# A decoder layer on one core: inputs' statistics at a pass's end, queries by VectorE, weights by column blocks, an early tile plan

## The chip, the cores and the metric

The kernel runs on one core of one Trainium2 chip. The metric is device time in microseconds (us), from the launch to the end of the program. The engines are TensorE (PE, with its weight loads as PEld), VectorE (DVE), ScalarE (ACT), GpSimd (POOL) and SyncE (SP), which only issues DMAs here. Each runs its own instructions in order and waits on semaphores for the others.

## The reference

A decoder layer over 16 batches of 256 tokens with 256 features, in float32. Three blocks follow each other, each with a residual sum and a layer norm behind it:

```
x = layernorm(x + attn(x)); x = layernorm(x + xattn(ctx, x, mask)); x = layernorm(x + moe(x))

attn:  xn = LN(x); q,k,v,p,y = split(xn @ W_in.T)       # 16 heads of 32
       k = (1 - smear) * k + smear * k_prev             # k of the token before
       pos = cumsum(sigmoid(y)); mask = causal - (pos_i - pos_j)
       o = softmax(q k^T / s^2 / sqrt(32) + mask) @ v
       out = LN((silu(p) * o) @ W_out.T)
xattn: q = LN(latents) @ Wq; k,v = [LN(ctx), LN(latents)] @ Wkv   # 16 heads of 64, latents = x
       out = softmax(masked q k^T / 8) @ v @ Wout
moe:   top 2 of 8 experts by logits = x @ Wr + br, gates by softmax over the two
       y = gelu(x @ W1[e] + b1[e]) @ W2[e] + b2[e]      # 256 -> 1024 -> 256
```

## The kernel before

There are three phases with a barrier of all engines behind each. Products that need more than one pass of PE's short format are made in parts: an operand is cast to fp32r (`_hi`), the rest is `_lo`, and three matmuls hi*hi, lo*hi, hi*lo take the place of an fp32 one. As a rule ACT casts the high part and POOL subtracts for the low one; for `win_lo` it is DVE.

**Self phase** (`self_phase`, span 0 to about 666 us). One pass is one batch: 16 steps, one head each. In step i, DVE takes the scores of head i (`masked_scores`, L725 and L727), ACT the exponentials (`exps`, L484), PE transposes them into `ptb` (L895) and ACT copies `ptb` to `pt` (`take_transposed`, L490). Between these lies the work of the next batch's projections and the last batch's output. It is written down for each engine in a table `steps`, which lists what follows the head's own work in each step: on ACT `take_xt` (norm's affine part and `xn_hi`), `take_y`, `smear_k`, `high_k`, `take_q` (L512, one instruction for `q_t` and one for `q_hi` for each of four 128x256 blocks out of PSUM), `take_output`, `tanh_p`; on DVE `forget_gates` and `place_pos` (the cumulated gates), `take_k`, `x_stats`, `silu`, `half_p`, `gate`, and `out_stats`, `centred`, `residual_sum`, `residual_stats` of the batch before; on PE the projection of y (L838, fp32), chunks of k, q, p and v in parts (L847), two output projections. SP spreads q, k and the positions to `q_parts` and `k_parts` by DMA, group by group. 15 passes run in a hardware loop, the 16th is written out. Ahead of the loop the first batch's projections are made: all of the weights are loaded first (`in_weights`), then split (L468 to L469 on ACT, L632 to L633 on DVE), and DVE's first statistics come behind that.

**Cross phase** (`cross_phase`, to about 2110 us). One pass is one batch of 20 steps (16 for the heads). PE makes scores, transposes, sums of values (`values`, L1817, a pair of heads each, m = 0 to 7), outputs, and in between the projections of the next batch: `context_transposed`, `latents_transposed`, then keys and queries in 12 parts (`KQ`), and values. `scores(b + 1, 0)` is made near a pass's end; `values(b, 7)` is PE's last work of the pass, and `scores(b + 1, 1)` its first of the next. DVE's `masked_scores` (L1553) frees the scores' two banks, copies parts out of PSUM (L1532), and takes the next inputs' statistics in step 1 and norms them in step 2 (`zlat`, `zctx`, L1494). POOL makes low parts (`low_part`, L1254; `low_ox`, L1261 for `x_ox_lo`) and all three inverse roots of a pass at its start (L1232, L1234), and scatters the expert lists. ACT casts and takes the summed values (`x_ox`, L1365; `x_ox_hi`, L1366). Again 15 passes loop, and the 16th is written out. PE waits here before each pair of scores:

```
            def scores(b, i):
                m, c = divmod(i, TC)
                pe.wait_ge(score_taken.sem, score_taken.at(b, 2 * i))
```

so `scores(b, 1)` needs both `masked_scores` of head pair 0, of which units 0 and 1 are DVE's first work in a pass.

**Expert phase** (`expert_phase`). DVE works out a plan from the `counts` of tokens of each expert: `tile_base` and `tile_expert` for 39 tiles of 256 tokens (ten steps, L2284 to L2301). SP waits for it (L2043) and loads tokens, then weights; POOL gathers rows (L2159). The tiles run in a loop.

## Time and profile before

| | us |
|---|---|
| median of 3 runs | 2677.26 |
| lowest and highest | 2676.36, 2679.8 |
| the profiled execution, its own time | 2674.3 |
| its span, first to last instruction | 2672.5 |
| granted clock, mean | 0.959 of full speed |

Where the span goes: the self loop has a period of 37.84 us (one pass from 333.17 to 371.01) and the cross loop one of 86.6 (DVE's first masked scores of a pass at 1406.38 and, five passes on, at 1839.44). The profile names an instruction by its line, engine and operation, `out<-in`, with its start and duration; the brackets behind it hold the idle time of the engine ahead of it and what released it, "issue" being nothing that the profile shows. A granted clock of 1.00 is 2.4 GHz, 0.50 is 1.2 GHz.

### The profile page before, as it was taken

The page shows a single profiled execution, that of the slowest core. Times are in us where ns is not written, and L with a number is a line of the kernel's source. Part 1 is how long each engine was busy: PE and PEld are TensorE (multiplying, and loading weights), DVE is VectorE, ACT ScalarE, POOL GpSimd, SP SyncE. Part 2 cuts the span into 40 slices and gives each one's busy share as a digit, 9 for nine tenths or more (in the row PEclk, how much of TensorE's full clock was granted, in tenths as well). Part 3 has the DMA queues.
Part 4 walks back from the last instruction along what each step waited for, and adds up shares of the span by engine and source line. Part 5 has one row for each costly group of instructions (what it writes and reads, how often), then busy time and mean ns, then how long its engine had stood idle before and what let it go on. Part 6 is the DMA issues. An engine that isn't in the chain of part 4 may idle for free. (4 is left out here: it accounts for less than half of the span.)

```text
span 2672.5 us, 62026 instructions
## 1 busy us (share of the span) xinstructions
PE 2363.7 (88%) x18020; PEld 1960.6 (73%) x18020; DVE 1866.2 (70%) x5239; ACT 1760.6 (66%) x4480; POOL 1033.2 (39%) x1112
## 2 busy tenths in 40 slices
PE   5888888886799999999999999999999379999991
PEld 4676777674577777777777777777776279999990
DVE  5666766666577766876677666776686368788776
ACT  4888888885466666666566666766576256676662
POOL 3453444444443333333333334333332134444434
PEclk8999999999899999999999999999999689999995
DMA  4645554453100000000000000000000166777765
GB/s 126 175 109 116 126 130 107 111 120 80 33 10 16 17 17 1 16 17 17 3 15 16 17 9 8 16 17 17 1 16 9 65 221 226 242 235 229 240 220 197
DMA packets 160230, 224.40 MB, mean 84 GB/s; under 512 B 33873, under 2 KB 127697, under 8 KB 159569
## 3 DMA queue, kind: packets, MB, share of 16 engines
q1 hardware_dynamic: 149040, 201.88, 26.9%
q0 software_dynamic: 9664, 20.53, 2.3%
q14 instruction: 122, 0.99, 0.1%
q10 hardware_dynamic: 1376, 0.54, 0.1%
q8 instruction: 28, 0.46, 0.1%
HBM read 140.15 MB, written 24.01 MB: 61 GB/s over the span
## 5 line engine op out<-in xcount | busy, mean ns | idle before, releaser
L1358 ACT COPY x_pt<-x_ptb 128x512 f32<-128x512 f32 x512 | 272.2, 583 | 193.6 <-PE x_ptb L1800 192.9
L1553 DVE CUSTOM_DVE_ANT_0 wox<-x_score,x_mask_add 128x512 f32<-128x512 f32 x352 | 239.3, 683 | 166.5 <-PE x_score L1788 115.3
L1352 ACT ACTIVATE wox<-wox,x_low 128x512 f32<-128x512 f32 x352 | 251.8, 718 | 100.8 <-DVE x_low L1553 97.4
L1254 POOL TENSOR_TENSOR x_k_lo<-x_whole,x_k_hi 128x512 fp32r<-128x512 f32 x128 | 164.5, 1285 | 336.8 <-ACT x_k_hi L1399 335.1
L484 ACT ACTIVATE prob<-prob,low 128x128 f32<-128x128 f32 (+1 forms) x512 | 233.7, 468 | 55.3 <-DVE low L727 54.0
L1817 PE MATMUL x_av<-x_pt,x_vx 128*64 128x256 f32 x2048 | 249.3, 385 | 0.6 <-ACT x_ox_hi L1366 0.6
L1532 DVE COPY x_whole<-x_proj 128x512 f32<-128x512 f32 x192 | 130.6, 686 | 128.4 <-PE x_proj L1718 127.1
L1564 DVE TENSOR_SCALAR wox<-wox,x_rden 128x512 f32<-128x512 f32 x352 | 201.9, 615 | 0.6
L2217 ACT ACTIVATE h_t<-h_bank,b_s 128x256 f32<-128x256 f32 x312 | 130.8, 470 | 107.2 <-PE h_bank L2436 99.7
L2436 PE MATMUL h_bank<-xg_hi,w_hi 128*128 128x256 f32 x624 | 177.9, 285 | 22.1 <-DVE xg_lo L2309 20.7
L1817 PEld LDWEIGHTS x_av<-x_pt,x_vx 128*64 128x64 f32 x2048 | 135.5, 136 | 80.8 <-issue 11.8
L1800 PE MATMUL x_ptb<-ident,wox 128*128 128x128 f32 x1408 | 183.5, 273 | 9.3 <-ACT x_pt L1358 6.9
L2168 POOL DMA_INDIRECT expert_rows<-y_s,tokens x78 | 98.8, 1267 | 234.6 <-DVE y_s L2344 222.7
L1352 ACT ACTIVATE x_more_probs<-x_more_probs,x_low 128x512 f32<-128x512 f32 x160 | 114.8, 722 | 102.3 <-DVE x_low L1553 102.3
L725 DVE CUSTOM_DVE_ANT_0 prob<-score,causal 128x128 f32<-128x128 f32 x256 | 74.0, 289 | 152.3 <-PE score L887 142.0
L895 PE MATMUL ptb<-ident,prob 128*128 128x128 f32 x774 | 131.5, 280 | 54.4 <-ACT pt L490 54.3
L2436 PE MATMUL h_bank<-xg_hi,w_lo 128*128 128x256 f32 x624 | 177.3, 284 | 0.0
L2436 PE MATMUL h_bank<-xg_lo,w_hi 128*128 128x256 f32 x624 | 177.2, 284 | 0.0
L2450 PE MATMUL y_bank<-w_hi,h_hi 128*128 128x256 f32 x624 | 176.7, 283 | 0.0
L2450 PE MATMUL y_bank<-w_lo,h_hi 128*128 128x256 f32 x624 | 175.2, 281 | 0.0
L2450 PE MATMUL y_bank<-w_hi,h_lo 128*128 128x256 f32 x624 | 174.8, 280 | 0.0
L1800 PEld LDWEIGHTS x_ptb<-ident,wox 128*128 128x128 f32 x1408 | 158.1, 140 | 20.9 <-DVE wox L1564 13.4
(296 smaller groups left out, 8080.0 us busy)
## 6 DMA issues: line engine op xcount, KB each, us to landing
w_s<-w SPq DMA_DIRECT2D x156, 512.0 KB, 4.9
k_parts<-k_hi SPq DMA_DIRECT2D x128, 128.0 KB, 2.4
q_parts<-q_hi SPq DMA_DIRECT2D x128, 128.0 KB, 2.4
k_parts<-pos_parts SPq DMA_DIRECT2D x128, 64.0 KB, 2.4
k_parts<-k_lo SPq DMA_DIRECT2D x64, 128.0 KB, 2.4
q_parts<-q_lo SPq DMA_DIRECT2D x64, 128.0 KB, 2.4
w_s<-expert_rows SPq DMA_DIRECT2D x16, 512.0 KB, 5.0
b_s<-b SPq DMA_DIRECT2D x39, 128.0 KB, 3.0
```

Source lines behind the costliest of these rows:

```text
L484: ins = nc.scalar.activation(s, s, ACT.Exp, bias=low[:, u, c:c + 1], scale=-1.0, accum_out=den[:, u, c:c + 1])
L895: ins = transpose(ptb[u % 2][:, i * P:(i + 1) * P], prob[:, u % PROB_RING, i * P:(i + 1) * P], ident[:])
L1254: pool.tensor_tensor(part_of(n, q_lo, k_lo), whole_of(n), part_of(n, q_hi, k_hi).bitcast(F32), ALU.subtract).then_inc(low_ready.sem, 1)
L1352: nc.scalar.activation(slot, slot, ACT.Exp, bias=low[:, u:u + 1], scale=-1.0, accum_out=den[:, u:u + 1]).then_inc(exp_ready.sem, 1)
L1358: nc.scalar.copy(pt[:, u % PX_RING, :], ptb[u % 2][:, :]).then_inc(pt_taken[u % 2].sem, 1)
L1553: dve.tensor_tensor_reduce(prob_slot(u), score[u % 2][:, :], mask_add[:, :], -X_SCALE, 3.0e38, ALU.add, ALU.min, low[:, u:u + 1]).then_inc ...
L1564: ins = dve.tensor_scalar(slot, slot, rden[:, u:u + 1], None, ALU.mult)
L1800: ins = transpose(ptb[o][:, n * P:(n + 1) * P], prob_slot(u)[:, n * P:(n + 1) * P], ident[:])
L1817: ins = matmul(av[DH_X * o:DH_X * (o + 1), 0:S], vx[:, n, DH_X * h:DH_X * (h + 1)], pt[:, u:u + 3:2, n * P:(n + 1) * P], start=(n == 0), s ...
L2217: ins = nc.scalar.activation(h_t[m % 2][:, n, :], h_bank[m][:, n * SLOTS:(n + 1) * SLOTS], ACT.Gelu, bias=b1_s[i][:, f:f + 1])
L2436: ins = matmul(h_bank[m][:, n * SLOTS:(n + 1) * SLOTS], w[a][:, k, f * P:(f + 1) * P], xs[z][:, k, :], start=(k == 0 and a + z == 0), stop ...
L2450: ins = matmul(y_bank[i][:, c * D:(c + 1) * D], h[a][:, f, c * P:(c + 1) * P], w[z][:, f, :], start=(f == 0 and a + z == 0), stop=(f == FC ...
```

## The change

It has four parts, all in what is done when and by whom; what is computed stays the same.

1. **Start of the self phase.** DVE's first work is `x_stats(-1)`; most memsets move to POOL, between its first steps. `w_in` is loaded in column blocks, k first with y and the small ones (`first_in`), then q, p, v (`more_in`), and ACT and DVE split it block by block; the loads of `wo` move from ACT's queue to SP's. PE transposes x before its set-up matmuls and waits for each block apart.
2. **Self loop.** DVE takes the queries out of PSUM (`take_q`, steps 8 and 9), ACT only casts them (`high_q`, steps 9 and 10). ACT copies `pt` ahead of a step's other parts. The y projection is made in parts, in step 3 instead of 2, and ACT's `take_y` moves to step 4. On DVE `forget_gates`, `centred`, `place_pos`, `silu`, `residual_sum` and `residual_stats` move to later steps.
3. **Cross loop.** `input_stats` and `input_normalised` of the next batch move to steps 18 and 19 of the pass before; POOL's two roots for them move behind its last `low_ox`; the first batch's stand before the loop.
4. **Tile plan.** The ten steps stand at the end of the cross phase; SP, and no longer POOL, waits for the last scatters.

The diff, cut to these:

```diff
+            sp.dma_start(win_s[:, :, column_blocks["k"]], w_in_rows[:, :, column_blocks["k"]]).then_inc(first_in, 16)
+            sp.dma_start(col[:], cols).then_inc(first_in, 16)
+            sp.dma_start(win_y[:], w_in_rows[:, :, 4 * D_EXP:W_COLS]).then_inc(first_in, 16)
+            for block in ("q", "p", "v"):
+                sp.dma_start(win_s[:, :, column_blocks[block]], w_in_rows[:, :, column_blocks[block]]).then_inc(more_in, 16)
...
+            pool.memset(out_s[:], 0.0).then_inc(consts, 1)
             x_normalised(-1)
-            pool.wait_ge(in_weights, N_IN)
+            pool.memset(pt[:], 0.0).then_inc(consts, 1)
             low_x(-1)
+            pool.memset(prob[:], 0.0).then_inc(consts, 1)
+            pool.memset(v_a[:], 0.0).then_inc(consts, 1)
             low_k(-1)
...
+            def high_weights(block):
+
+                for k in range(KC):
+                    if block == "p":
+                        ins = nc.scalar.copy(gate_columns(win_hi, k), gate_columns_of(win_s, k))
+                    else:
+                        ins = nc.scalar.copy(win_hi[:, k, column_blocks[block]], win_s[:, k, column_blocks[block]])
+                ins.then_inc(consts_a, 1)
...
-            def take_q(b, n, i):
+            def high_q(b, n):
                 f = QP + n
-                if n == 0 and i == 0:
+                if n == 0:
                     act.wait_ge(q_split.sem, q_split.at(b - 1, 2))
-                filled(b, f)
-                m = 2 * n + i
-                for dst in (q_t, q_hi):
-                    ins = nc.scalar.activation(dst[:, m, :], proj[f % 2][:, i * S:(i + 1) * S], ACT.Identity,
-                                               bias=q_bias[:, m:m + 1], scale=q_scale[:, m:m + 1])
-                if i == 1:
-                    taken(ins, f)
+                act.wait_ge(proj_taken[f % 2].sem, proj_taken[f % 2].at(b, f // 2 + 1))
+                nc.scalar.copy(q_hi[:, 2 * n:2 * n + 2, :], q_t[:, 2 * n:2 * n + 2, :]).then_inc(q_hi_ready.sem, 1)
 
             def smear_k(b, n):
...
-            steps = {1: [take_xt], 3: [take_y], 4: [lambda b: smear_k(b, 0)], 5: [lambda b: smear_k(b, 1)], 6: [lambda b: high_k(b, 0)],
-                     7: [lambda b: high_k(b, 1), lambda b: take_q(b, 0, 0)], 8: [lambda b: take_q(b, 0, 1)], 9: [lambda b: take_q(b, 1, 0)],
-                     10: [lambda b: take_q(b, 1, 1), take_output(0)], 11: [take_output(1)], 13: [lambda b: tanh_p(b, 0)],
-                     14: [lambda b: tanh_p(b, 1)]}
...
+            steps = {1: [take_xt], 4: [take_y, lambda b: smear_k(b, 0)], 5: [lambda b: smear_k(b, 1)], 6: [lambda b: high_k(b, 0)],
+                     7: [lambda b: high_k(b, 1)], 9: [lambda b: high_q(b, 0)], 10: [lambda b: high_q(b, 1), take_output(0)],
+                     11: [take_output(1)], 13: [lambda b: tanh_p(b, 0)], 14: [lambda b: tanh_p(b, 1)]}
             outputs = {10: [take_output(0)], 11: [take_output(1)]}
 
             def one_pass(b, parts):
 
                 for i in range(HEADS):
                     exps(b, i)
+                    take_transposed(*unit(b, i - COPY_LAG))
                     for part in parts.get(i, ()):
                         part(b)
-                    take_transposed(*unit(b, i - COPY_LAG))
 
             with act.Fori(0, B - 1) as b:
...
+            def take_q(b, n):
+                f = QP + n
+                if n == 0:
+                    dve.wait_ge(q_split.sem, q_split.at(b - 1, 2))
+                filled(b, f)
+                for i in range(2):
+                    m = 2 * n + i
+                    ins = dve.tensor_scalar(q_t[:, m, :], proj[f % 2][:, i * S:(i + 1) * S],
+                                            q_scale[:, m:m + 1], q_bias[:, m:m + 1], ALU.mult, ALU.add)
+                taken(ins, f)
...
+            x_stats(-1)
+            dve.memset(one_keep[:], 1.0)
+            dve.memset(den[:], 1.0)
+            dve.wait_ge(consts, N_CONSTS)
...
+            low_weights("q")
+            forget_gates(-1)
+            low_weights("p")
+            take_k(-1, 0)
+            place_pos(-1)
+            low_weights("v")
+            take_k(-1, 1)
...
-                     4: [lambda b: one_over_sums(b, 0), forget_gates],
+                     4: [lambda b: one_over_sums(b, 0)],
                      5: [lambda b: widen(b, 0), lambda b: gate(b - 1, 3)],
-                     6: [lambda b: take_k(b, 0), lambda b: centred(b - 1)],
-                     7: [lambda b: take_k(b, 1)],
-                     8: [lambda b: one_over_sums(b, 1), silu],
-                     9: [lambda b: widen(b, 1), place_pos],
-                     10: [lambda b: x_stats(b + 1)],
-                     11: [lambda b: residual_sum(b - 1)],
-                     12: [lambda b: one_over_sums(b, 2), lambda b: residual_stats(b - 1)],
+                     6: [lambda b: take_k(b, 0), forget_gates],
+                     7: [lambda b: take_k(b, 1), lambda b: centred(b - 1)],
+                     8: [lambda b: one_over_sums(b, 1), lambda b: take_q(b, 0)],
+                     9: [lambda b: widen(b, 1), lambda b: take_q(b, 1)],
+                     10: [place_pos, lambda b: x_stats(b + 1)],
+                     11: [silu],
+                     12: [lambda b: one_over_sums(b, 2), lambda b: residual_sum(b - 1)],
                      13: [lambda b: widen(b, 2), lambda b: half_p(b, 0)],
-                     14: [lambda b: half_p(b, 1), lambda b: gate(b, 0)],
-                     15: [lambda b: gate(b, 1)]}
-            last = {**steps, 4: steps[4][:1], 6: steps[6][1:], 7: [], 9: steps[9][:1], 10: [], 13: steps[13][:1], 14: steps[14][1:]}
+                     14: [lambda b: gate(b, 0), lambda b: half_p(b, 1)],
+                     15: [lambda b: gate(b, 1), lambda b: residual_stats(b - 1)]}
+            last = {**steps, 6: [], 7: steps[7][1:], 10: [], 14: steps[14][:1]}
+            for i in (8, 9, 13):
+                last[i] = steps[i][:1]
 
             def one_pass(b, parts):
...
             def project_y(b):
                 bk_ = free(b, YP)
-                in_sbuf(b, XT)
-                full(project(bk_[0:HEADS, 0:S], lambda k: win_y[:, k, :], lambda k: xn_t[:, k, :], KC))
+                pe.wait_ge(xn_split.sem, xn_split.at(b, 1))
+                full(project_parts(bk_[0:HEADS, 0:S], lambda a, k: (win_y_hi, win_y_lo)[a][:, k, :],
+                                   lambda a, k: xn_parts[a][:, k, :]))
...
-            split_parts = {3: [k_chunks[0]], 4: k_chunks[1:3], 5: k_chunks[3:], 6: q_chunks[0:2], 7: q_chunks[2:3], 8: q_chunks[3:],
+            split_parts = {3: [inputs[1], k_chunks[0]], 4: k_chunks[1:3], 5: k_chunks[3:], 6: q_chunks[0:2], 7: q_chunks[2:3], 8: q_chunks[3:],
                            12: p_chunks[0:2], 13: p_chunks[2:], 14: v_parts[:1], 15: v_parts[1:]}
-            whole_parts = {0: inputs[:1], 2: inputs[1:2], 9: outputs[:1], 10: outputs[1:]}
+            whole_parts = {0: inputs[:1], 9: outputs[:1], 10: outputs[1:]}
 
...
+            for ln in (LN_LAT, LN_CTX):
+                reciprocal_root(0, ln)
             ox_over = {1: 2, 3: 3, 6: 4, 8: 5, 10: 6, 11: 7}
             with pool.Fori(0, B - 1) as b:
                 lows_over(b, 0)
-                for ln in LNS:
-                    reciprocal_root(b, ln)
+                reciprocal_root(b, LN_X2)
...
+                for ln in (LN_LAT, LN_CTX):
+                    reciprocal_root(b + 1, ln)
                 list_extended(b)
...
-            steps = {0: [last_values], 1: [v_part(V1, 1, 1), input_stats], 2: [input_normalised], 3: [residual_sum], 4: [v_part(V1, 3, 1), x2_of],
+            steps = {0: [last_values], 1: [v_part(V1, 1, 1)], 3: [residual_sum], 4: [v_part(V1, 3, 1), x2_of],
                      7: [part(0)], 8: [part(1), best_two], 9: [part(2)], 10: [part(3), list_places], 11: [part(4)],
                      12: [part(5), part(6)], 13: [part(7)], 14: [part(8)], 15: [part(9)], 16: [v_part(V0, 1, 0), part(10), spread_mask],
-                     17: [part(11)]}
+                     17: [part(11)], 18: [lambda b: input_stats(b + 1)], 19: [lambda b: input_normalised(b + 1)]}
...
+            input_stats(0)
+            input_normalised(0)
             dve.wait_ge(weights_split, N_WEIGHTS + 1)
             with dve.Fori(0, B - 1) as b:
...
+            def step(ins, n):
+
+                ins.then_inc(plan, 1)
+                dve.wait_ge(plan, n)
+
+            dve.wait_ge(counts_ready, 1)
+
+            step(dve.tensor_tensor(has_tile[:], counts[:].unsqueeze(2).broadcast_to([P, E, MAX_TILES]),
+                                   bound[:].unsqueeze(1).broadcast_to([P, E, MAX_TILES]), ALU.is_gt), 1)
...
-            sp.wait_ge(plan, N_PLAN)
+            sp.wait_ge(scattered.sem, scattered.at(B, scattered.per))
```

How the order moves at the places that count. **DVE at the end of the cross loop's body**, before: the last part of the keys is copied, then comes the branch (`x_whole` holds the projected part, `x_low` the row minima that `masked_scores` leaves).

```order
L1545 TENSOR_SCALAR x_mask_add<-x_mask_raw 128x256 [waits x_score_taken,x_mask_loaded]
L1530 REGISTER_ALU
L1465 REGISTER_ALU [waits x_low_ready]
L1532 COPY x_whole<-x_proj 128x512 [waits x_proj_filled]
L1661 REGISTER_ALU
L1661 COMPARE_AND_BRANCH
L1553 ISA wox,x_low<-x_score,x_mask_add 128x512 [waits x_mask_ready,x_pt_filled,x_score_filled]
```

and now, with the statistics of latents and context and their norming ahead of the branch (`x_x_raw` holds the latents):

```order
L1606 COPY x_whole<-x_proj 128x512 [waits x_proj_filled]
...
L1564 BN_AGGR x_mv<-x_stat 128x2 [waits x_half_stats0]
...
L1580 ISA [waits x_rstd_ready0]
L1568 TENSOR_SCALAR x_zlat<-x_x_raw,x_mv,x_rstd 128x256 [waits x_keys_split]
...
L1580 REGISTER_ALU [waits x_rstd_ready0]
L1568 TENSOR_SCALAR x_zctx<-x_ctx_raw,x_mv,x_rstd 128x256 [waits x_keys_split]
...
L1737 REGISTER_ALU
L1737 COMPARE_AND_BRANCH
L1627 ISA wox,x_low<-x_score,x_mask_add 128x512 [waits x_mask_ready,x_pt_filled,x_score_filled]
```

Two waits for POOL's `rstd` now stand between the last part and the next pass's first masked scores.

**POOL at the same place**, before (`x_entry_f` is the list's token number):

```order
L1254 TENSOR_TENSOR x_q_lo<-x_whole,x_q_hi 128x512 [waits x_high_ready,x_low_ready]
L1259 REGISTER_ALU
L1261 TENSOR_TENSOR x_ox_lo<-x_ox,x_ox_hi 128x256 [waits x_av_taken]
L1279 ISA
L1302 REGISTER_ALU [waits x_scattered]
L1302 COMPARE_AND_BRANCH
```

and now:

```order
L1325 TENSOR_TENSOR x_q_lo<-x_whole,x_q_hi 128x512 [waits x_high_ready,x_low_ready]
L1330 REGISTER_ALU
L1332 TENSOR_TENSOR x_ox_lo<-x_ox,x_ox_hi 128x256 [waits x_av_taken]
L1301 ISA
L1303 TENSOR_SCALAR x_var_eps<-x_mv 128x2 [waits x_stats_ready0]
L1305 TENSOR_TENSOR x_rstd<-x_var_eps,x_minus_half 128x2 [waits x_var_ready0]
L1301 REGISTER_ALU
...
L1350 ISA
L1375 REGISTER_ALU [waits scattered]
L1375 COMPARE_AND_BRANCH
```

The two roots (the second pair left out) now follow `x_ox_lo`, which waits for the values that ACT takes (`x_av_taken`).

**ACT in steps 7 and 8 of the self loop**, before:

```order
L532 CAST k_hi<-k_t 128x512 [waits proj_taken1]
L508 ISA
L476 REGISTER_ALU [waits q_split]
L512 ACTIVATE q_t<-proj,q_bias,q_scale 128x256 [waits proj_filled]
L512 ACTIVATE q_hi<-proj,q_bias,q_scale 128x256
L489 REGISTER_ALU [waits pt_filled]
L490 COPY pt<-ptb 128x384 [waits av_done]
```

and now, from step 7 to 9:

```order
L515 COPY pt<-ptb 128x384 [waits av_done]
L552 CAST k_hi<-k_t 128x512 [waits proj_taken1]
L505 REGISTER_ALU
L509 ACTIVATE prob,den<-prob,low 128x128 [waits score_taken]
L509 ACTIVATE prob,den<-prob,low 128x256
L515 COPY pt<-ptb 128x384 [waits av_done,pt_filled]
```

The copy to `pt` now stands ahead of the step's parts, and no query is taken here; one cast `q_hi<-q_t` of 128x512 each follows in steps 9 and 10.

## Rows read from the trace of the kernel before

**Rows 1.** The page, busy us of each engine (share of the span) and instructions:

```profile
PE 2363.7 (88%) x18020; PEld 1960.6 (73%) x18020; DVE 1866.2 (70%) x5239; ACT 1760.6 (66%) x4480; POOL 1033.2 (39%) x1112
```

**Rows 2.** PE's waits, 120 to 620 us (total, times, longest); one pass's window:

```profile
PE ptb L895 <- ACT pt L490: 44.7, 26, 2.3
PE proj L838 <- ACT q_hi L512: 15.6, 13, 1.2
...
333.17:371.01 37.84, 32.79 (x262) 27.41 (x260) 25.89 (x113) 31.40 (x105) 17.33 (x18) 0.95 0.52 118
```

**Rows 3.** PE's waits in the cross loop, 760 to 2000 us:

```profile
PE x_score L1788 <- DVE x_low L1553: 25.0, 52, 0.9
PE x_ptb L1800 <- ACT x_pt L1358: 6.5, 14, 0.5
```

**Rows 4.** Timelines of ACT, DVE, POOL and PE at the start: start, duration:

```profile
15.79 0.20 ACT L465 ACTIVATE smear<-smls 128x4 f32<-128x4 f32 x1 [6.39 <-DMA wo<-w_out_t]
...
23.15 0.74 DVE L645 BATCH_NORM_STATS2 stat<-x_raw 128x6 f32<-128x256 f32 x2
...
25.75 2.46 POOL L412 TENSOR_SCALAR zx<-x_raw,mv,rstd 128x256 f32<-128x256 f32 x2 [0.22 <-POOL rstd L372]
...
28.35 1.09 PE L855 MATMUL proj<-ident,zx 128*128 128x128 f32 x4 [7.12 <-POOL zx L412]
...
52.61 0.64 PE L887 MATMUL score<-k_parts,q_parts 128*128 128x256 f32 x4
```

**Rows 5.** Self loop: PE, ACT in one pass, a window, DVE's group of `p_half`:

```profile
357.96 0.55 PE L895 MATMUL ptb<-ident,prob 128*128 128x128 f32 x3 [2.27 <-ACT pt L490]
...
378.90 1.32 PE L838 MATMUL proj<-wo,x_pt 128*128 128x256 f32 x5 [1.20 <-ACT q_hi L512]
...
370.74 0.63 ACT L532 CAST k_hi<-k_t 128x512 fp32r<-128x512 f32 x1
371.24 0.59 ACT L512 ACTIVATE q_t<-proj,q_bias,q_scale 128x256 f32<-128x256 f32 x1
371.70 0.58 ACT L512 ACTIVATE q_hi<-proj,q_bias,q_scale 128x256 fp32r<-128x256 f32 x1
...
359.00:361.00 2.00, 2.00 (x8) 1.16 (x7) 0.12 (x1) 1.82 (x7) 0.95 (x2) 0.50 0.88 234
...
L693 DVE TENSOR_SCALAR p_half<-proj,bp 128x256 f32<-128x256 f32 x56 | 24.5, 479 | 10.6 <-PE proj L847 10.6
```

**Rows 6.** Timelines of DVE, PE, ACT, POOL at a boundary of cross passes:

```profile
1056.40 0.69 DVE L1532 COPY x_whole<-x_proj 128x512 f32<-128x512 f32 x1 [3.86 <-PE x_proj L1718]
1060.14 0.69 DVE L1553 CUSTOM_DVE_ANT_0 wox<-x_score,x_mask_add 128x512 f32<-128x512 f32 x1 [3.04 <-issue]
...
1061.73 1.95 PE L1817 MATMUL x_av<-x_pt,x_vx 128*64 128x256 f32 x16
1063.61 0.50 PE L1788 MATMUL x_score<-x_k_hi,x_q_hi 64*128 64x512 f32 x2
...
1064.00 0.38 ACT L1366 CAST x_ox_hi<-x_av 128x256 fp32r<-128x256 f32 x1
...
1064.55 0.74 POOL L1261 TENSOR_TENSOR x_ox_lo<-x_ox,x_ox_hi 128x256 fp32r<-128x256 f32 x1 [2.15 <-ACT x_ox_hi L1366]
1070.37 0.22 POOL L1232 TENSOR_SCALAR x_var_eps<-x_mv 128x2 f32<-128x2 f32 x1 [5.07 <-DVE x_mv L1490]
...
1071.41 0.22 POOL L1232 TENSOR_SCALAR x_var_eps<-x_mv 128x2 f32<-128x2 f32 x1
...
1074.16 0.73 DVE L1494 TENSOR_SCALAR x_zctx<-x_ctx_raw,x_mv,x_rstd 128x256 f32<-128x256 f32 x2
```

**Rows 7.** PE's timeline behind its longest idle time, first and 25th matmul:

```profile
2169.42 0.57 PE L2436 MATMUL h_bank<-xg_hi,w_hi 128*128 128x256 f32 x1 [14.88 <-DVE xg_lo L2309]
...
2174.70 0.30 PE L2436 MATMUL h_bank<-xg_hi,w_hi 128*128 128x256 f32 x1
```

**Rows 8.** SP's waits, 2085 to 2126 us:

```profile
SPq L2043 <- DVE tile_base L2301: 4.6, 1, 4.6
```

More of the change, by code:

```diff
@@ new lines, in _ @@
+            x_stats(-1)
+            dve.memset(one_keep[:], 1.0)
+            dve.memset(den[:], 1.0)
+            dve.wait_ge(consts, N_CONSTS)
+            for g in range(HPC):
+                ins = dve.tensor_copy(q_parts[3 * DH_A:P, g, :, :],
+                                      own_rows[3 * DH_A:P, g, :].unsqueeze(2).broadcast_to([P - 3 * DH_A, EC, S]))
+            ins.then_inc(consts_v, 1)
+            dve.wait_ge(first_in, N_FIRST_IN)
+            dve.wait_ge(consts_a, 2)
+            dve.tensor_scalar(unsmear[:], smear[:], -0.5, 0.5, ALU.mult, ALU.add).then_inc(consts_v, 1)
@@ new lines, in _ @@
+            low_weights("k")
+            dve.wait_ge(consts_a, 4)
+            dve.tensor_tensor(win_y_lo[:], win_y[:], win_y_hi[:].bitcast(F32), ALU.subtract).then_inc(consts_v, 1)
+            dve.memset(silu_p, 0.0)
+            dve.memset(gated_t, 0.0)
+            low_weights("q")
[5 more added lines that the diff above has]
+            take_k(-1, 1)
+            for m in range(EC):
+                rows_m = slice(DH_A * m, DH_A * (m + 1))
+                ins = dve.tensor_copy(bp[rows_m, :], bp_by_place[rows_m, :, m])
@@ L774, in _ @@
+            ins.then_inc(consts_v, 1)
+            for n in range(2):
+                take_q(-1, n)
+            dve.wait_ge(consts_v, N_BIASES - 1)
+            dve.tensor_scalar(half_bp[:], bp[:], 0.5, None, ALU.mult).then_inc(consts_v, 1)
+            dve.wait_ge(bias_spread, EC)
+            dve.tensor_copy(bv_row[:], score[0][:, :]).then_inc(consts_v, 1)
             for n in range(2):
@@ L944, in _ @@
             n_first = 2 + 2 * EC
-            for part in inputs[:n_first]:
+            inputs[0](-1)
+            for g in range(HPC):
+                ins = matmul(av[g // 2][:, (g % 2) * S:(g % 2 + 1) * S], ident[:], causal[:], start=True, stop=True)
+            ins.then_inc(av_done.sem, 1)
+            for i in range(3):
+                ins = transpose(ptb[(HEADS - COPY_LAG) % 2][:, i * P:(i + 1) * P], ident[:], ident[:])
+            ins.then_inc(pt_filled.sem, 1)
+            pe.wait_ge(first_in, N_FIRST_IN)
+            for m in range(EC):
+                transpose(score[0][:, m * P:(m + 1) * P], bv[:, m:m + 1].broadcast_to([P, P]), ident[:]).then_inc(bias_spread, 1)
+            pe.wait_ge(consts_v, N_SPLIT["y"])
+            for part in inputs[1:2 + EC]:
+                part(-1)
+            pe.wait_ge(consts_v, N_SPLIT["q"])
+            for part in inputs[2 + EC:n_first]:
                 part(-1)
@@ L1504, in input_normalised @@
                     dve.wait_ge(rstd_ready[ln].sem, rstd_ready[ln].at(b, NTH[ln]))
-                    if not isinstance(b, int):
+                    if not (isinstance(b, int) and b < 0):
                         dve.wait_ge(keys_split.sem, keys_split.at(b - 1, n + 1))
```

248 lines of the change are left out of this document (109 added, 139 removed).

## The prediction

> **What bounds the kernel now.** I read the table of busy time first: TensorE (PE) is busy for 2363.7 of 2672.5 us [rows 1]. It is the engine to follow in both attention phases, so the next views are its waits, one window for each loop. In the self loop, 13 passes show 44.7 us behind ACT's copies of the transposed probabilities (`pt`) and 15.6 us behind ACT's queries (`q_hi`) [rows 2]: 60.3 / 13 = 4.6 us in a pass of 37.84 us, the window of one pass [rows 2]. In the cross loop PE waits much less: 25.0 + 6.5 us over 14 periods of 86.6 us [rows 3], 2.2 us each. So edits that spare ACT in the self loop have something to win, and **nothing in the cross loop can win more than 2.2 us a pass, while anything that delays PE there is paid whole, 15 times.** That asymmetry decides this case.
>
> **Start of the self phase.** Before, ACT starts at 15.79, behind the last of all the weights; DVE takes the first statistics at 23.15, behind memsets, casts and the whole weight split; POOL norms the first rows at 25.75 for 2.46 us; PE transposes them at 28.35 and has its first scores at 52.61 [rows 4]. Now DVE begins with the statistics. They can end at about 4.5 (an estimate: 1.1 us behind rows whose load is issued first); with roots of 1.04 [rows 6], the norming of 2.46 and a memset ahead of them, normed rows stand near 9.5. From the transposition to the scores it took 24.3 us (28.35 to 52.61), which gives 34; a second memset before POOL's low part, ACT's wait for the key block and three splits laid between add 2 to 4. First scores near 37, **15 us earlier** (bounds 10 and 18). The `wo` loads now issue on SP between the blocks; they land beside the computation, and cost nothing as long as the query block is there by about 18. The cross weights stand behind SP's first spreads, so they move forward with them, and so does the next load of rows.
>
> **Self loop.** Eight ACT instructions (`q_t`, `q_hi`), which follow each other by 0.46 (371.24, 371.70), become two casts of twice the width, for which the `k_hi` cast stands, 0.50 from start to start (370.74, 371.24) [rows 5]: 8 x 0.46 - 2 x 0.50 = 2.7 us less ACT in steps 7 to 10, just where ACT is never idle. Two PE waits lie there: 1.20 us at 378.90 on `q_hi` [rows 5] and one on `pt`, which is what the 44.7 / 13 = 3.4 us of that kind leave beside the one of 2.27 us: 1.2. Both should go: 2.4. The y projection leaves step 2 and becomes six short matmuls instead of two fp32 ones; I take 0.3 us for it. Copying `pt` ahead of the other parts of a step shortens the wait of 2.27 us at 357.96 [rows 5], since ACT then no longer takes `xn_t` first; I take 0.4 of it. Against this stands DVE: four more instructions of 0.48 us (`p_half` is of their kind and shape [rows 5]), 1.9 us in steps 8 and 9, on an engine busy 25.89 of 37.84 us [rows 2]. I keep all of it off the path, since silu, `place_pos`, `centred` and the residual's steps leave those steps for later ones; if that cover is gone, 1.9 us a pass. Sum 2.4 + 0.3 + 0.4 = **3.1 us a pass, 46 us in 15** (bounds 1.5 and 4.5, so 22 and 68; the upper one is reached if the clock, 0.50 in the window after the 2.27 us wait [rows 5], no longer falls).
>
> **Cross loop: where the time is lost.** Statistics and norming of the next inputs move from steps 1 and 2 to the very end of the pass before. The order of DVE's instructions shows two waits on `rstd` there, in front of the loop's branch, and the order of POOL's has both roots behind the last `x_ox_lo`. I walk the chain with the times of the boundary near 1060 [rows 6]. PE sums head pair 7 from 1061.73 to 1063.68; ACT casts its result at 1064.00; POOL's `x_ox_lo` starts at 1064.55 and ends at 1065.29. Only now come the roots. Before they stood at 1070.37 and 1071.41, a pitch of 1.04 [rows 6], so LAT's is now ready at 1066.3 and CTX's at 1067.4. DVE, its statistics long done, norms `zctx` (0.73 [rows 6]) from 1067.5 to 1068.2, and only then reaches the branch. **Behind that in the queue stand the masked scores of the next pass.** From the last instruction of one pass (1056.40 + 0.69) to the first of the next (1060.14) DVE shows 3.04 us which the trace gives to "issue", not to PE's scores [rows 6]. I take 2.8 of it: `masked_scores` 0 at 71.0, 1 at 71.65, done at 72.3. PE's `scores(1)` waits for both; before, it went straight on at 1063.61 [rows 6]. **PE stands from 63.68 to 72.3, 8.7 us.** While it stands the clock falls. After 14.88 us of idling 24 matmuls took 5.28 us (2169.42 to 2174.70) [rows 7], at half speed, so 2.6 lost; after 2.27 us the window of 2 us behind it ran at 0.50, 1.0 or more lost [rows 5]. I take 2.3, nearer to the longer idle. Against it stand the 2.2 us of waits [rows 3], which I give back in full, since DVE is lighter in steps 1 to 4. One pass: 8.7 + 2.3 - 2.2 = **+8.8 us**. This holds for 14 jumps; the 15th pass falls through into the unrolled last one, without the 2.8: +6.0. Sum 14 x 8.8 + 6.0 = 129. Bounds: with no loss by the clock 95, with 2.6 of it and nothing given back 167.
>
> The Trainium skill ("Runtime: NRT & Kernel Launch", section Instruction fetch mechanics) says that a taken branch whose target lies outside the two pages held forces a fetch of that page before execution goes on. The trace agrees with it by a gap at the jump, 3.04 us [rows 6]; whether the fetch begins only at the branch, so that a wait ahead of it covers nothing, no row shows. By the page the sum stands as above; with a fetch beside the wait it would be that of rival 1 below.
>
> **Entry to the cross loop.** The first statistics now stand before the loop, where PE waits for its first masked scores too. Two roots (2.08) and `zctx` (0.73) [rows 6] come between POOL's last low part and them: **+2.8 us** (bounds 0 and 5).
>
> **Plan of the expert tiles.** SP waited 4.6 us for `tile_base` after the barrier [rows 8]. The ten steps now run on DVE before it, beside POOL's four last scatters, which take longer. SP's wait for the landed lists takes the place of POOL's, and nothing else is queued behind it than the loads themselves. **-4.6 us** (bounds 3 and 6).
>
> **Sum.** -15 - 46 + 129 + 2.8 - 4.6 = +66. Against the profiled execution, 2674.3 us, that is 2740; the median of the runs shown lies 3 us above it, which the range covers.
>
> **Rivals.**
> 1. *The jump's gap runs beside the wait.* If DVE's 2.8 us are over by the time that `zctx` is, PE stands 5.9 us in all passes: 15 x (5.9 + 2.3 - 2.2) = 90, total +27, **2701 us**. For: it is "issue" time, which a longer stand ahead could hide. Against: in the row it follows its engine's last instruction [rows 6], and the same queue now ends later.
> 2. *The self loop becomes DVE's.* Its added 1.9 us, and a body of 163 instructions for 157 by the order, come onto the path, or a gap like that of the cross loop appears at its jump. The 46 are lost: **2786 us**. Against: DVE's 25.89 us [rows 2] leave 9 of the new period.
> 3. *The boundary is half covered, the faster side.* One mechanism: the roots run as soon as the statistics are there, between two low parts of POOL (near 1060.5), ahead of `x_ox_lo`. Then `zctx` is done at 1063.3, the masked scores at 1067.4, PE stands 3.8 us and loses 1.5 by the clock: 14 x 3.1 - 1.5 = 42, total -21, **2653 us**. It decides at 8.7 + 2.3 = 11.0 us of stand and clock, which would have to be under 2.2 + 63 / 15 = 6.4. Against: POOL's instructions run in the order written, and that has `x_ox_lo` first.
>
> **How the numbers follow.** The forecast has 0.66, rival 1 0.12, rival 2 0.12, rival 3 0.08, and 0.02 is for no change. The forecast's own bounds: the self loop 24 more or 22 less, clock and given-back waits some 35 either way, the start 5; not all fall the same way, so about 2700 to 2780. With both slower rivals the range is 2692 to 2788, which leaves out rival 3 and little else. Slower by over 0.2% (about what a measurement of this kernel can tell from no change): 0.66 + 0.12 + 0.12 = 0.90; faster 0.08; same 0.02.
>
> **What the new profile would show.** PE waiting for DVE's `x_low` 8 to 9 us at each boundary of the cross loop, with a granted clock of about 0.5 in the 2 us after it; DVE waiting there for POOL's `x_rstd`, and POOL for ACT's `x_ox_hi`; a period of 95.4 us for 86.6; no wait left in steps 2 to 5. In the self loop a period of 34.7, with ACT idle somewhere in steps 8 to 10; first scores near 37; SP issuing the first tokens about 1 us after the barrier. I am wrong if PE's wait at the boundary is under 6 us, or if the self loop's period is still above 37.

## The result, and the profile after

| | before | after |
|---|---|---|
| median, us | 2677.11 (4 runs) | 2780.7 (4 runs, 2778.84 to 2783.04) |
| ratio after / before | | 1.038, 95% interval 1.0365 to 1.0396 |
| span of the profiled execution, us | 2672.5 | 2779.2 |
| period of the self loop, us | 37.7 | 35.0 |
| period of the cross loop, us | 86.6 | 97.2 |

The kernel became slower by 104 us; the forecast had 63 and a range up to 2788. The sign, the place and the mechanism were as forecast, the size was not. The two periods are read from the branches at the ends of DVE's loops. Below are those of the self loop and then of the cross loop, in the changed kernel (duration in ns, first and last start). There are 15 branches each, so (565.5 - 75.1) / 14 = 35.0 and (2122.7 - 761.5) / 14 = 97.2.

```profile
L852 DVEq COMPARE_BRANCH  x15: 50/56/68, 75.1 to 565.5; - x15
```

```profile
L1737 DVEq COMPARE_BRANCH  x15: 60/68/74, 761.5 to 2122.7; - x15
```

This is the boundary of two cross passes in the changed kernel, with PE, ACT, POOL and DVE in turn; these rows answer to [rows 6]:

```profile
1144.15 1.95 PE L1919 MATMUL x_av<-x_pt,x_vx 128*64 128x256 f32 x16
1155.94 0.79 PE L1890 MATMUL x_score<-x_k_hi,x_q_hi 64*128 64x512 f32 x2 [9.85 <-DVE x_low L1627]
...
1146.14 0.37 ACT L1438 COPY x_ox<-x_av 128x256 f32<-128x256 f32 x1 [2.88 <-PE x_av L1919]
1146.41 0.38 ACT L1439 CAST x_ox_hi<-x_av 128x256 fp32r<-128x256 f32 x1
...
1146.97 0.72 POOL L1332 TENSOR_TENSOR x_ox_lo<-x_ox,x_ox_hi 128x256 fp32r<-128x256 f32 x1 [2.17 <-ACT x_ox_hi L1439]
...
1148.97 0.84 POOL L1305 TENSOR_TENSOR x_rstd<-x_var_eps,x_minus_half 128x2 f32<-128x2 f32 x1
...
1148.82 0.73 DVE L1568 TENSOR_SCALAR x_zlat<-x_x_raw,x_mv,x_rstd 128x256 f32<-128x256 f32 x2 [7.24 <-POOL x_rstd L1305]
1149.93 0.73 DVE L1568 TENSOR_SCALAR x_zctx<-x_ctx_raw,x_mv,x_rstd 128x256 f32<-128x256 f32 x2 [0.37 <-POOL x_rstd L1305]
1154.58 0.69 DVE L1627 CUSTOM_DVE_ANT_0 wox<-x_score,x_mask_add 128x512 f32<-128x512 f32 x1 [3.92 <-issue]
```

The brackets name what each row waited for: PE's scores waited for DVE's masked scores, DVE's norming for 7.24 us on POOL's root, POOL's `x_ox_lo` (behind which it makes the roots) on ACT's `x_ox_hi`, and ACT on PE's sum of values. Between `zctx` and the masked scores lies the jump, with 3.92 us of "issue". It is the chain that the prediction walked. PE stands 9.85 us here, and 9.5 to 9.9 in all 14 passes behind a jump, where before it went straight on. At the last boundary no branch is taken, and there it stands 5.84:

```profile
2124.58 0.80 PE L1890 MATMUL x_score<-x_k_hi,x_q_hi 64*128 64x512 f32 x2 [5.84 <-DVE x_low L1627]
```

Behind the stand the clock is down. These windows of the changed kernel give the length, the busy us of PE, PEld, DVE, ACT and POOL, and then the granted clock:

```profile
1156.00:1158.00 2.00, 2.00 (x8) 1.25 (x9) 0.71 (x2) 0.83 (x4) 0.00 (x0) 0.50 0.00 0
1158.00:1160.00 2.00, 2.00 (x10) 1.82 (x10) 1.95 (x7) 0.00 (x0) 0.00 (x0) 0.59 0.00 0
```

That is 2 x 0.50 + 2 x 0.41 = 1.8 us lost, in a loop that ran at 1.00 before. The matmuls themselves say 1.7 here: from these scores to the next ones it takes 6.20 us (1155.94 to 1162.14), and before it took 4.54 (1063.61 to 1068.15). At the next boundary it takes 7.24 us (from 1252.62), and the 14 boundaries alternate between these two sizes. On average it is 6.74, so the clock costs 2.2 us a pass. PE's waits from 760 to 2050 us, against [rows 3]:

```profile
PE x_score L1890 <- DVE x_low L1627: 150.0, 52, 9.9
```

Of the 150 us, 137 are the 14 boundaries. The wait on ACT's `x_pt` (6.5) is gone, and of the 25.0 us on DVE 13 are left. These small stands stay in each pass:

```profile
1168.87 0.50 PE L1890 MATMUL x_score<-x_k_hi,x_q_hi 64*128 64x512 f32 x2 [0.67 <-DVE x_low L1627]
1172.90 0.50 PE L1890 MATMUL x_score<-x_k_hi,x_q_hi 64*128 64x512 f32 x2 [0.18 <-DVE x_low L1627]
1179.71 0.50 PE L1890 MATMUL x_score<-x_k_hi,x_q_hi 64*128 64x512 f32 x2 [0.16 <-DVE x_low L1627]
```

Together they are 1.0 us a pass. So a period grows by the stand, 137 / 14 = 9.8 on average, and by 2.2 for the clock, and gives back 2.2 - 1.0 = 1.2. That is +10.8, and the branches say +10.6.

PE's waits in the self loop of the changed kernel, 120 to 600 us, against [rows 2]:

```profile
PE proj L896 <- POOL xn_lo L413: 24.5, 12, 2.1
PE ptb L943 <- ACT pt L515: 12.2, 17, 0.9
PE proj L896 <- DVE k_t L676: 7.4, 13, 1.1
```

The waits on ACT have gone from 60.3 to 12.2 us, and a new one of 2.04 us a pass has come: the y projection, now in parts, waits for the low part of `xn`. Behind it the clock falls too, to 0.50 in the window from 328 to 330 us; over 120 to 540 us it is 0.96, for 0.95 before (120 to 600 us).

The start and the expert plan came as forecast. PE's first scores stand at 37.19 for 52.61 [rows 4]; SP issues the first tokens at 2221.69, 1.1 us behind the barrier, with no wait for a plan [rows 8]:

```profile
37.19 0.64 PE L935 MATMUL score<-k_parts,q_parts 128*128 128x256 f32 x4
```

```profile
2221.69 0.36 SPq L2131 DMA_DIRECT2D tokens<-expert_list  x1
```

### The profile page after: what moved, and what is told of

It reads as the page before. It is cut to its first block and busy times, and to the rows that moved or that the text cites. A ratio compares the mean times of both kernels' runs of the same rounds, so it can differ in the third digit from the quotient of the medians.

```text
span 2779.2 us, 62141 instructions
## 1 busy us (share of the span) xinstructions
PE 2387.6 (86%) x18052; PEld 1993.7 (72%) x18052; DVE 1898.8 (68%) x5316; ACT 1721.5 (62%) x4389; POOL 1060.2 (38%) x1120
## 5 line engine op out<-in xcount | busy, mean ns | idle before, releaser
L1890 PE MATMUL x_score<-x_k_hi,x_q_hi 64*128 64x512 f32 x512 | 132.7, 514 | 163.5 <-DVE x_low L1627 162.9
L1890 PEld LDWEIGHTS x_score<-x_k_hi,x_q_hi 64*128 64x128 f32 x512 | 49.4, 189 | 217.8 <-DVE x_low L1627 169.3
L1820 PE MATMUL x_proj<-x_keys_hi,x_wkv_hi 128*128 128x256 f32 x512 | 154.7, 302 | 7.8 <-POOL x_keys_lo L1311 5.7
```

The costliest lines, as they stand in the source:

```text
L1820: ins = matmul(out, lhs(i, k), rhs(j, k), start=(k == 0 and i + j == 0), stop=(k == KC - 1 and i == 1))
L1890: ins = matmul(score[o][:, :], (q_hi, q_lo)[a][rows, m, tokens], (k_hi, k_lo)[z][rows, m, :], start=(a + z == 0), stop=(z == 1))
```

## The experiments

In what follows, a kernel's time is the median of its runs, with its ratio to the kernel before as run beside it on the same chip (2677 to 2680 us). "As e4" and the like compare medians.

**e1_cross_back**: the changed kernel with its third part undone.

```diff
-            steps = {0: [last_values], 1: [v_part(V1, 1, 1)], 3: [residual_sum],
+            steps = {0: [last_values], 1: [v_part(V1, 1, 1), input_stats], 2: [input_normalised], 3: [residual_sum],
-                     17: [part(11)], 18: [lambda b: input_stats(b + 1)], 19: [lambda b: input_normalised(b + 1)]}
+                     17: [part(11)]}
...
-                for ln in (LN_LAT, LN_CTX):
-                    reciprocal_root(b + 1, ln)
                 list_extended(b)
```

> The changed kernel with the cross loop's part undone: statistics in step 1, norming in step 2, all three roots at the start of a pass, nothing ahead of the loop. Theory: the whole loss sits at the boundary of the cross passes, and the other parts gain 15 (start) + 36 (self loop, 15 x 2.4) + 5 (plan) = 56: about 2621 us, a cross period of 86.6, no wait of PE over 1 us in that loop. Rival: the loss is that of the loop's body as laid out in this program (a longer or shifted program), not of the moved steps: the period stays above 90 and the time above 2680.

Measured: 2627.97 us, ratio 0.9815 (0.9798 to 0.9831). The cross period is back to (1964.3 - 746.6) / 14 = 87.0 us. The rival, a loss by where the loop lies in the program, has fallen. The other three parts gain 49 us, 7 fewer than expected; about 5 of these are the period, which is 0.4 us a pass above the 86.6 of before.

**e2_cross_only**: the kernel before with the third part alone (the diff of e1 turned round).

> The kernel before with the cross loop's part alone. Theory: +10.6 us in each of 14 periods, some 6 in the last, 2.5 at the entry, that is +156 to +159: about 2835 us, with PE standing 9.7 us at each boundary. Rival: part of the loss comes from the other parts (start, self loop, plan), then under 2815. Whether DVE's gap at the jump is 2.8 as before or 3.9 as in the changed kernel tells whether it hangs on what stands ahead of the branch or on where the program lies: by the first it is 3.9 here too, by the second 2.8 to 3.0.

Measured: 2835.97 us, ratio 1.0593 (1.0574 to 1.0613), 159 us more than before. At a boundary PE shows the same stand:

```profile
1111.80 0.80 PE L1793 MATMUL x_score<-x_k_hi,x_q_hi 64*128 64x512 f32 x2 [9.86 <-DVE x_low L1556]
```

The third part costs all that is lost, in either program (153 us in the changed one, by e1). DVE's gap at the jump is 3.5 to 3.95 us here, over 14 passes, nearly as in the changed kernel (3.6 to 4.0), so it doesn't hang on where the program lies.

**e3_roots_first**: the changed kernel with the two roots ahead of the last `low_ox`.

```diff
                     low_part(b, n)
+                    if n == 11:
+                        for ln in (LN_LAT, LN_CTX):
+                            reciprocal_root(b + 1, ln)
                     if n in ox_over:
                         low_ox(b, ox_over[n])
...
-                for ln in (LN_LAT, LN_CTX):
-                    reciprocal_root(b + 1, ln)
                 list_extended(b)
```

> The changed kernel with POOL's two roots ahead of its last low part of the values (behind the last low part of the queries). Theory: the chain of the boundary is POOL's order, then DVE's two normings, then the jump, each added to the last. The roots then run from 62.4 to 64.5 on the clock of the boundary near 1060, the normings end at 65.3, the masked scores at 70.5: PE stands 6.8 for 9.8 us, -3 us in 14 passes: about 2738 us. Rival (the gap of the jump lies beside DVE's wait for the roots and grows by what the wait loses, 2.8 to 3.9): the stand stays over 8.5, the time over 2760.

Measured: 2732.52 us, ratio 1.0209 (1.0185 to 1.0233). PE and DVE at a boundary of it:

```profile
1047.64 0.80 PE L1891 MATMUL x_score<-x_k_hi,x_q_hi 64*128 64x512 f32 x2 [6.51 <-DVE x_low L1628]
...
1046.27 0.69 DVE L1628 CUSTOM_DVE_ANT_0 wox<-x_score,x_mask_add 128x512 f32<-128x512 f32 x1 [3.08 <-issue]
```

POOL's order carries 48 us of the loss. The stand falls by 3.3 us at this boundary (6.5 to 7.2 over the 14), where 3 had been worked out, and the time with it. The gap did not grow when the wait shrank; it shrank too, to 3.1 to 3.5 in most passes.

**e4_stats_only**: the changed kernel with the norming back in step 2; only the statistics stay at the end of the pass before.

```diff
-            steps = {0: [last_values], 1: [v_part(V1, 1, 1)], 3: [residual_sum],
+            steps = {0: [last_values], 1: [v_part(V1, 1, 1)], 2: [input_normalised], 3: [residual_sum],
-                     17: [part(11)], 18: [lambda b: input_stats(b + 1)], 19: [lambda b: input_normalised(b + 1)]}
+                     17: [part(11)], 18: [lambda b: input_stats(b + 1)]}
...
             input_stats(0)
-            input_normalised(0)
```

> The changed kernel with the norming back in step 2, while the statistics stay at the end of the pass before, with POOL's roots as changed: DVE waits for nothing ahead of the branch. Theory: statistics end near 59.3, the gap of 2.9 to 3.9 follows, the masked scores end at 63.6 to 64.6, so PE stands 0 to 1 us. Time 2612 to 2635 us (2621 for the part undone). The waits of steps 2 to 5 fall from 2.2 to about 1.5. Rival (the 2.2 us of statistics alone already push the jump past PE): a stand of 2 us or more with the clock falling behind it, above 2650.

Measured: 2606.32 us, ratio 0.9734 (0.9716 to 0.9751), 22 us under e1. The cross period is (1945.0 - 749.1) / 14 = 85.4, less than before the change (86.6). The time lies 6 us under the expected range. DVE at the boundary, and the largest of PE's stands in that pass:

```profile
1008.70 0.69 DVE L1627 CUSTOM_DVE_ANT_0 wox<-x_score,x_mask_add 128x512 f32<-128x512 f32 x1 [3.27 <-issue]
```

```profile
1021.32 0.50 PE L1889 MATMUL x_score<-x_k_hi,x_q_hi 64*128 64x512 f32 x2 [0.67 <-DVE x_low L1627]
```

PE has no stand at the boundary at all. So moving the statistics, which wait for nothing, was worth 1.6 us a pass against e1, 22 us in all. Moving the norming in front of the branch as well, a step that waits for another engine, cost the 174 us that lie between e4 and the changed kernel.

**e10_wait_alone**: e4 with one wait more ahead of the branch and no work more. It belongs to the same question.

```diff
-                     17: [part(11)], 18: [lambda b: input_stats(b + 1)]}
+                     17: [part(11)], 18: [lambda b: input_stats(b + 1)], 19: [lambda b: apart(ox_ready, ox_ready.at(b, XC))]}
```

> e4_stats_only with one wait more and no work more: in step 19, ahead of the branch, DVE waits until POOL has made the last low part of the values (x_ox_lo of pair 7), which is what stands ahead of the roots in the changed kernel. Theory: the wait alone carries most of the loss. It is over at 1065.3 on the clock of the boundary, then comes the jump, then two masked scores of 1.3 us. With a gap of 3.3 as in e4 PE stands 6.3, with one of 3.9 as in the changed kernel 6.9; with 1.7 lost by the clock that is 8.0 to 8.6 in 14 passes: 2718 to 2732. A gap near 3.9 would say that it grows with DVE's wait ahead of the branch, one near 3.3 that it does not. Rival: roots and normings, 2.8 us, are the whole of it, and the wait is covered: under 2660.

Measured: 2727.13 us, ratio 1.0185 (1.0158 to 1.0212), 121 us over e4 and in the expected range. PE, POOL and DVE at a boundary of it:

```profile
1044.90 0.80 PE L1889 MATMUL x_score<-x_k_hi,x_q_hi 64*128 64x512 f32 x2 [6.60 <-DVE x_low L1627]
...
1039.17 0.72 POOL L1332 TENSOR_TENSOR x_ox_lo<-x_ox,x_ox_hi 128x256 fp32r<-128x256 f32 x1 [2.17 <-ACT x_ox_hi L1439]
...
1043.54 0.69 DVE L1627 CUSTOM_DVE_ANT_0 wox<-x_score,x_mask_add 128x512 f32<-128x512 f32 x1 [9.75 <-issue]
```

A wait without any work costs 121 of the 174 us by which the changed kernel lies above e4. The trace puts all of DVE's 9.75 us down to "issue"; POOL's row ends at 1039.89, so 3.65 us of it come behind the wait (3.6 to 3.9 over the 14 passes). The gap of the jump was not covered by the wait, and the first rival of the prediction has fallen. The last boundary says the same, where no branch is taken: PE stands 3.64 us there in e10, 3.34 in e3 and 5.84 in the changed kernel, about 3 to 4 us less than behind each jump.

The self loop was taken apart on e4.

**e5_y_behind**: PE's y projection and first key chunk behind the transposes of step 3.

```diff
-            split_parts = {3: [inputs[1], k_chunks[0]], 4: k_chunks[1:3], 5: k_chunks[3:],
+            split_parts = {4: k_chunks[1:3], 5: k_chunks[3:],
-            whole_parts = {0: inputs[:1], 9: outputs[:1], 10: outputs[1:]}
+            whole_parts = {0: inputs[:1], 3: [inputs[1], k_chunks[0]], 9: outputs[:1], 10: outputs[1:]}
```

> e4_stats_only, with PE's y projection and first key chunk of step 3 written behind that step's transposes and values instead of ahead of them. It asks what the stand of 2.04 us at step 3 of the self loop is worth, in which PE waits for POOL's xn_lo. Theory: the transposes and the values of the step fill 0.5 to 1 us of it, and the clock, which falls behind a stand of 2 us, falls less: 10 to 20 us less, 2586 to 2596. Rival: PE's stand is only shown there, and ACT's and DVE's chain sets the period: within 4 us of 2606.

Measured: 2606.67 us, as e4. The stand moved and kept its size; it is now on the transposes, put ahead:

```profile
334.95 0.55 PE L943 MATMUL ptb<-ident,prob 128*128 128x128 f32 x3 [1.85 <-ACT pt L515]
```

The reordering filled nothing of the stand, and my theory fell. The time lies in the rival's bounds; that ACT's and DVE's chain sets the period, as it says, isn't shown by that.

**e6_queries_back**: the queries of the loop taken by ACT again.

```diff
-                     7: [lambda b: high_k(b, 1)], 9: [lambda b: high_q(b, 0)], 10: [lambda b: high_q(b, 1), take_output(0)],
+                     7: [lambda b: high_k(b, 1), lambda b: act_q(b, 0, 0)], 8: [lambda b: act_q(b, 0, 1)], 9: [lambda b: act_q(b, 1, 0)],
+                     10: [lambda b: act_q(b, 1, 1), take_output(0)],
...
-                     8: [lambda b: one_over_sums(b, 1), lambda b: take_q(b, 0)],
-                     9: [lambda b: widen(b, 1), lambda b: take_q(b, 1)],
+                     8: [lambda b: one_over_sums(b, 1)],
+                     9: [lambda b: widen(b, 1)],
```

> e4_stats_only, with the queries of the loop taken out of PSUM by ACT again, in steps 7 to 10 (two instructions for each of four blocks), and none of it on DVE. By the step of the prediction, 2.4 us a pass come back, 36 us in 15 passes: about 2642. Rival, from the changed kernel's trace, where the self loop won 2.4 in all and stands are left at steps 2, 3 and 6: the relief of ACT is worth all of it, and the other edits nothing or less (then over 2642 too, which e7 and e8 tell apart); or the relief lies beside another limit, and only 15 us come back, about 2621.

Measured: 2654.19 us, ratio 0.9897 (0.9879 to 0.9914): 48 us over e4, 3.2 a pass. The period is (613.1 - 77.9) / 14 = 38.2, longer than before the change (37.7), and the old wait is back, longer:

```profile
334.67 1.97 PE L904 MATMUL proj<-wo,x_pt 128*128 128x256 f32 x8 [1.85 <-ACT q_hi L582]
```

So the queries on DVE gain 48 us, and the other edits of the self loop together lose some of it, 0.5 us a pass (38.2 for 37.7).

**e7_copy_last**: ACT's copy to `pt` behind the other parts, as before.

```diff
                     exps(b, i)
-                    take_transposed(*unit(b, i - COPY_LAG))
                     for part in parts.get(i, ()):
                         part(b)
+                    take_transposed(*unit(b, i - COPY_LAG))
```

> e4_stats_only, with ACT's copy to pt behind the other parts of each step of the self loop, as before. The prediction put 0.4 us a pass on this order, 6 us: 2612. Rival: without it the stand of 2.27 us at step 2 is back on top of the one of 2.04 us on xn_lo: 1.5 us or more a pass, over 2628.

Measured: 2591.59 us, ratio 0.9668 (0.9652 to 0.9684): 15 us less than e4, where both theories had it slower. Two rows of PE:

```profile
353.61 0.55 PE L943 MATMUL ptb<-ident,prob 128*128 128x128 f32 x3 [2.21 <-ACT pt L515]
354.68 0.28 PE L896 MATMUL proj<-xn_hi,win_y_hi 128*16 128x256 f32 x1 [0.29 <-POOL xn_lo L413]
```

The old stand of 2.2 us is back, but the one on `xn_lo` has shrunk from 2.04 to 0.29, and one of 0.70 on `pt`, a step earlier, has gone. The traces show two causes beside each other. With ACT's copies first, `xn_hi` is cast 3.0 us behind PE's transposes of `zx` (326.58 against 323.57 in e4), and with the copies last 2.6 us (352.56 against 349.93). And the granted clock is 0.50 from 328 to 334 us in e4, behind the stand, while it is 1.00 from 352 to 362 us in e7. How the 15 us divide between the two isn't shown.

**e8_y_whole**: the y projection as one fp32 product in step 2, as before. ACT's `take_y` goes back to step 3 with it, and the first key chunk now waits for `xn_lo`.

```diff
-                pe.wait_ge(xn_split.sem, xn_split.at(b, 1))
-                full(project_parts(bk_[0:HEADS, 0:S], lambda a, k: (win_y_hi, win_y_lo)[a][:, k, :],
-                                   lambda a, k: xn_parts[a][:, k, :]))
+                in_sbuf(b, XT)
+                full(project(bk_[0:HEADS, 0:S], lambda k: win_y[:, k, :], lambda k: xn_t[:, k, :], KC))
...
-            whole_parts = {0: inputs[:1], 9: outputs[:1], 10: outputs[1:]}
+            whole_parts = {0: inputs[:1], 2: inputs[1:2], 9: outputs[:1], 10: outputs[1:]}
```

> e4_stats_only, with the y projection as before: one fp32 product in step 2, ahead of the wait for the low part of xn, and taken in step 3. The prediction put a gain of 0.3 us a pass on the parts, so undoing them costs 5 us: 2611. Theory from the changed kernel's trace: the parts wait for POOL's xn_lo, the fp32 product does not, so PE works 1 us of the 2.04 it now stands, and the clock falls less: 5 to 15 us less, 2591 to 2601.

Measured: 2579.37 us, ratio 0.9625 (0.9609 to 0.9642): 27 us less than e4, more than either expectation had, and the fastest of all. PE in steps 2 and 3, and a window of a whole pass:

```profile
347.75 1.03 PE L887 MATMUL proj<-xn_t,win_y 128*16 128x256 f32 x4 [0.54 <-DVE v_next L715]
...
349.68 0.36 PE L896 MATMUL proj<-xn_hi,win_hi 128*128 128x256 f32 x1 [0.47 <-POOL xn_lo L413]
```

```profile
320.00:354.00 34.00, 31.88 (x269) 27.02 (x269) 28.67 (x118) 29.24 (x100) 19.29 (x20) 1.00 0.59 135
```

The product fills the wait for `xn_lo`, no stand exceeds 0.7 us, and the granted clock is 1.00 through the pass for 0.95 [rows 2]. The period is (541.4 - 76.2) / 14 = 33.2, for 35.0 in e4. About 1.0 us of that is waits of PE (37.9 us over 120 to 540 us in e4, 25.8 in e8, 12 passes); the clock over the same stretch goes from 0.96 to 1.00.

**e9_both**: e7 and e8 in one.

> e8_y_whole and e7_copy_last in one: y projection whole in step 2, ACT's copy to pt behind a step's parts. Theory: both repair the same place, the path from zx to xn_lo at steps 1 to 3, so what they give does not add: the copy ahead of the parts was right once y fills the wait, and the old stand of 2.2 us at step 2 comes back: 2576 to 2590. Rival: two separate gains of 15 and 27 us add: 2564.

Measured: 2591.79 us, ratio 0.9667 (0.9649 to 0.9684), as e7, 12 us over e8 and 2 us above the expected range. The old stand is back:

```profile
322.42 0.55 PE L944 MATMUL ptb<-ident,prob 128*128 128x128 f32 x3 [2.22 <-ACT pt L515]
```

The two repairs are of the same place and don't add; with y whole, the copy ahead of the parts is the better order.

## Why the prediction was right, and where its sizes were off

*What bounds the kernel.* Right: the cross loop paid whole for a stand, 15 times. Of the 2.2 us a pass that it could win, e4 won 1.2 (85.4 for 86.6).

*Start, -15.* Right: -15.4, from the first scores (52.61 and 37.19). Not run alone.

*Self loop, -46.* The sum was too large, and its terms were wrong in both directions. Up to the first masked scores of the cross loop the forecast had 58.2 us for start, self loop and entry (15 + 46 - 2.8); measured were 714.26 - 668.66 = 45.6. With 15.4 for the start and 3.3 for the entry that leaves 33.5 for the self loop; its 14 periods alone gained 2.7 each, 37. Of the terms, each priced by undoing it in e4, "2.4 us for the queries" was 3.2 (e6, 48 us in all). "I take 0.3 us for it", the y projection in parts, was a loss of 1.8 (e8, 27 us): I counted PE's time for the product and missed that the parts wait for POOL's `xn_lo`, so that PE had no work left to fill that wait. "I take 0.4 of it", the copy ahead of the parts, was a loss of 1.0 beside the parts (e7, 15 us), where it delays ACT's `xn_hi` by 0.4 us and the clock is lower; with y whole it is a gain of 12 us (e9 against e8). These prices overlap and can't be added. The wait removed at step 2 came back at step 3 as another, with its fall of the clock.

*Cross loop, +129.* The chain was right link by link, and each link's time up to DVE's norming within 0.2 us: `zctx` ended 4.56 us behind PE's last values (1149.93 + 0.73 against 1144.15 + 1.95), and I had 1068.2 against 1063.68, 4.5. Two sizes were off. "I take 2.8 of it", the gap at the jump: 3.6 to 4.0 (1 us a pass, 15 in all). "The 2.2 us of waits, which I give back in full": 1.2, as three stands stay in each pass, of 0.67, 0.18 and 0.16 (another 15). "I take 2.3" for the clock was right, with 2.2 on average. What comes of it is +10.6 a period for 8.8, 149 us in 14 for 123. That the fall-through has no such gap held: PE stood 5.84 us there, and the forecast has 8.7 - 2.8 = 5.9.

*Rivals.* The first, the gap beside the wait, is refuted by the stand of 9.85 us and by e10. The second did not happen: the self loop's period fell to 35.0, and DVE's gap at its jump is 0.64 to 0.68 us, for 0.44 before. The third, the roots ahead of `x_ox_lo`, is refuted by POOL's rows above. Its size was also too kind: it had a stand of 3.8 us, having taken the roots to run at 1060.5, ahead of the last low part of the queries too, and a gap of 2.8; behind that part, where e3 has them, it was 6.5.

*Entry, +2.8.* Right: 3.3, for the masked scores began at 668.66, and in e1, which lacks the step, at 665.40.

*Plan, -4.6.* Right: -5.0. From DVE's `counts` to the barrier it was 12.5 us and is 11.2, and from there to the end 562.4 and now 558.7. Not run alone. The barrier came 5.7 us behind POOL's last scatter, for 7.0 before; what POOL does in the 9.3 us of its drain ahead of the barrier (5.6 before) stays open.

*Sum.* +107 by the spans for +66. Of the 41 us between them, 12.6 are from start, self loop and entry, 25.5 from the 14 periods (148.7 for 123.2), and some 3 from the last pass. At its start no branch is taken, but a few instructions later DVE shows 2.1 to 2.7 us of "issue" in e2, e3 and the changed kernel, behind its wait, where e1, e4 and the kernel before show 0.7. No run says why.

## What to carry to other kernels

Of two steps that move together, ask of each what it waits for: work that waits for nothing may stand ahead of a loop's branch, and fills an engine's idle end of pass (e4, 22 us gained); a wait on another engine there delays the whole next pass, with the jump on top of it (e10, 121 us lost). A saving in an engine's busy time says little when the instruction also filled a wait; look at what is late next before it is made shorter. And a path that waits only 2.2 us in 86.6 has little to win and much to lose by a reordering around it.
